# A row of mask biases in the head of a fused cross-attention, self-attention and FFN block: computed by VectorE in place of GpSimd

### Which function is being tuned?

```python
x = rmsnorm(hidden_states, norm_w)
q = (x @ wq.T).reshape(B, L, NH, HD)
k = (memory_tokens @ wk.T).reshape(B, M, NH, HD)
v = (memory_tokens @ wv.T).reshape(B, M, NH, HD)
attn = jnp.einsum('blhd,bmhd->bhlm', q, k) * scale
attn = jnp.where(memory_mask[:, None, None, :], attn, -jnp.inf)
attn = jax.nn.softmax(attn, axis=-1)
...
x = x + _L0_xattn_ref(_layernorm(x), ctx_2048, mask_BxS2_bk0, ...)
x = x + _L0_attn_ref(_layernorm(x), ...)    # causal self-attention, ternary weights
x = x + _L0_ffn_ref(_layernorm(x), ...)     # gated FFN, quantized
```

### Which lines change?

The instruction that makes `mrow`, with its wait for the mask's load, leaves GpSimd's program, where it stood ahead of the first `cTl`, and goes into VectorE's, between the normalization of the first query tile (`hn`) and the first low part (`wkTl`). Its operation, its operands and its signal stay the same.

```diff
             pool.wait_ge(L_tab, 16)
             q_root(0)
-            pool.wait_ge(L_mask, 16)
-            g.tensor_scalar(mrow[:, :], mask8[:, :], 1.0, -NEG, ALU.subtract, ALU.mult).then_inc(W_mb, 1)
             ct_lo(0, 0)
             ct_lo(0, 1)
...
             q_stats(0)
             q_norm(0)
+            dve.wait_ge(L_mask, 16)
+            v.tensor_scalar(mrow[:, :], mask8[:, :], 1.0, -NEG, ALU.subtract, ALU.mult).then_inc(W_mb, 1)
             dve.wait_ge(W_hi, 1)
             low(wkT[1][:, :, :], wraw[:, 0, :, :], wkT[0][:, :, :]).then_inc(W_lo, 1)
```

### What does the profiler show before the change?

How to read it: one execution, slowest core, us unless ns; L and a number is a source line. 1 busy time by engine, 2 the same in 40 slices (tenths; PEclk the granted TensorE clock), 3 DMA queues, 4 the chain that set the end, 5 groups by cost and what they waited for, 6 DMA issues and landing times. The chain is left out here.

```text
span 531.2 us, 20547 instructions
## 1 busy us (share of the span) xinstructions
PE 514.5 (97%) x7212; PEld 424.5 (80%) x7212; DVE 427.4 (80%) x1411; ACT 413.2 (78%) x1148; POOL 294.8 (55%) x519
## 2 busy tenths in 40 slices
PE   7899999999999999999999998999999999997997
PEld 6687887888887888788888877888887888776776
DVE  2487676897979798889979795888978986988975
ACT  4798988888889888888888895888888888682321
POOL 4525846666483847475674835575573838262410
PEclk9999999999999999999999998999999999998999
DMA  8553334132222324142332324142331221101000
GB/s 245 194 156 119 101 83 105 43 101 73 76 81 72 104 49 126 38 103 58 97 79 79 77 72 104 33 104 62 94 81 51 77 62 53 44 8 29 23 11 11
DMA packets 42804, 42.20 MB, mean 79 GB/s; under 512 B 16080, under 2 KB 33488, under 8 KB 42704
## 3 DMA queue, kind: packets, MB, share of 16 engines
q1 hardware_dynamic: 42704, 40.90, 28.4%
HBM read 38.13 MB, written 2.75 MB: 77 GB/s over the span
## 5 line engine op out<-in xcount | busy, mean ns | idle before, releaser
L1079 ACT ACTIVATE pr<-sm,nb 128x257 f32<-128x257 f32 x256 | 129.1, 508 | 7.5 <-DVE nb L1324 7.3
L1324 DVE CUSTOM_DVE_ANT_0 sm<-x_ps,mbias 128x257 f32<-128x257 f32 x256 | 102.0, 418 | 14.2 <-PE x_ps L1669 12.7
L850 POOL TENSOR_TENSOR cTl<-cx,cTh 128x512 fp32r<-128x512 f32 x64 | 81.5, 1291 | 14.9 <-ACT cTh L968 14.7
L1679 PE MATMUL x_ps<-tab,pr 128*128 128x128 f32 x512 | 71.0, 275 | 1.7 <-ACT pr L1079 1.5
L968 ACT ACTIVATE pt<-x_ps 128x512 f32<-128x512 f32 x112 | 64.6, 596 | 2.0 <-PE x_ps L1679 2.0
L856 POOL TENSOR_SCALAR rv<-mv 128x1 f32<-128x1 f32 x32 | 6.6, 206 | 107.4 <-DVE mv L1185 93.7
L1679 PEld LDWEIGHTS x_ps<-tab,pr 128*128 128x128 f32 x512 | 57.3, 141 | 5.9 <-ACT pr L1079 2.5
L858 POOL TENSOR_TENSOR sr<-sv,halfneg 128x20 f32<-128x20 f32 x16 | 57.3, 3583 | 1.3
L1549 PE MATMUL x_ps<-wvTh,cTh 128*128 128x256 f32 x256 | 57.6, 306 | 0.0
L1549 PE MATMUL x_ps<-wvTl,cTh 128*128 128x256 f32 x256 | 51.3, 282 | 0.0
L1549 PE MATMUL x_ps<-wvTh,cTl 128*128 128x256 f32 x256 | 51.3, 282 | 0.0
(11 more groups left out here) (210 smaller groups left out, 1291.4 us busy)
## 6 DMA issues: line engine op xcount, KB each, us to landing
cx<-in_ctx SPq DMA_DIRECT2D x64, 256.0 KB, 3.6
mbias<-mask_bias SPq DMA_DIRECT2D x64, 128.5 KB, 3.6
xq<-in_x SPq DMA_DIRECT2D x16, 128.0 KB, 2.3
xr<-in_x SPq DMA_DIRECT2D x16, 128.0 KB, 2.8
vx<-end_values SPq DMA_DIRECT2D x64, 32.0 KB, 2.4
wraw<-self_values SPq DMA_DIRECT2D x64, 32.0 KB, 2.1
out<-prep SPq DMA_DIRECT2D x16, 128.0 KB, 2.1
fraw<-in_L_ffn_w SPq DMA_DIRECT2D x2, 704.0 KB, 8.2
```

Of the source, the lines that this page charges most:

```text
L850: g.tensor_tensor(cT[1][:, :, b % BT, :], cx[:, b % BT, :, :], cT[0][:, :, b % BT, :].bitcast(F32), ALU.subtract).then_inc(A_ctl, 1)
L1079: sc.activation(pr[:, b % 2, gr, :], sm[:, b % 2, gr, :], ACT.Exp, bias=nb[:, n:n + 1], scale=-1.0, accum_out=st[:, 0, b, gr:gr + 1]).then ...
L1324: v.tensor_tensor_reduce(out=sm[:, b % 2, gr, :], in0=xb(f"S{b}", gr)[:, 0:LK], in1=mbias[:, b, :], scale=1.0, scalar=0.1 * NEG, op0=ALU.a ...
L1679: last = tr(xb(f"PT{b}{c}")[:, gr * P:(gr + 1) * P], pr[:, b % 2, gr, c * P:(c + 1) * P], ident)
```

### How fast was the old version?

| | before |
|---|---|
| Median of 3 runs | 530.54 us (528.8 to 530.58) |
| Profiled execution: its time, its span | 533.01 us, 531.2 us |
| TensorE matmul busy | 514.5 us (97%) |
| VectorE busy | 427.4 us (80%) |
| ScalarE busy | 413.2 us (78%) |
| GpSimd busy | 294.8 us (55%) |
| Mean granted TensorE clock | 0.994 |

### What happened to the run time?

The edit hardly moved the run time (+0.37%).

| | before | after |
|---|---|---|
| Median, 19 runs each | 529.38 us (527.15 to 530.59) | 531.76 us (528.67 to 535.08) |
| Ratio after to before | | 1.0037, 95% interval 1.002 to 1.0055 |
| Profiled execution: time, span | 533.01, 531.2 us | 530.63, 528.7 us |

The kernel is slower by 0.37%. The time of 531.76 us lies just inside the upper edge of the range (531.8), but a slightly faster kernel had been forecast. The two profiled executions stand the other way round, the one after the change being the shorter: single executions of one kernel spread over 3 to 6 us.

A forecast was written before the change was run, and what follows sets the result against it. The prediction took TensorE, busy for 97% of the span, as the bound. A head saving of about 0.55 us, with 0.3 to 0.9 us lasting to the end, gave 529.9 us, range 527.6 to 531.8.

The forecast's parts named there:

- The store of the row and VectorE's load: In the head, `mrow` takes 0.41 us in VectorE's 2.28 us idle stretch, delaying nothing; its store leaves 0.7 us earlier.
- The contention of `wkTl`: On VectorE in the head, `wkTl` runs beside `cTl` and ends at 9.4 us in place of 8.8.
- The saving in the head: TensorE's product with `cTl` starts near 9.8 us in place of 10.35, saving about 0.55 us of a 0.96 us wait.
- Most of it should last to the end.: With TensorE nearly full after the head, 0.3 to 0.9 us of 530 is saved at the end, about 0.1%.
- its other side: In the sixteen tiles, two or three added waits like the 0.96 us one give about 533.5 us; chance of slower 0.07.
- Less than the runs before differ among themselves.: For the whole kernel, the saving of 0.3 to 0.9 us is below the spread of the runs before.

### Why was the prediction wrong?

The forecast was 529.9 us, about half a microsecond faster than before; the kernel measured 531.76 against 529.38 us, 0.37% slower.

**The main cause.** What costs time is not that VectorE computes the row, but that GpSimd's first `cTl` starts about 1 us earlier and runs beside VectorE's `wkTl` (or beside `mrow`, which then holds `wkTl` up). The comparison is by the span times the mean granted clock, which leaves out the time that TensorE's stretches at 1.2 in place of 2.4 GHz are put at. The kernel before had 525.89 us there (95 runs, standard error 0.15) and the changed one 526.89 us (31 runs, 0.23): a loss of 1.0 us, 0.2%, with a standard error of 0.3. With the row left on GpSimd but moved behind the first `cTl`, which starts `cTl` early without giving VectorE anything, it was 526.66 us (24 runs, 0.28). With the change kept but `cTl` held until `wkTl` was done it was 525.65 us (12 runs, 0.36), and with the row computed on VectorE in addition and `cTl` left late it was 525.99 us (12 runs, 0.51). The last of these alone is too wide to decide (0.9 us below the changed kernel, with a standard error of 0.6); the one with `cTl` held is 1.2 us below it (0.4). All seven sets with a late first `cTl` lie at 525.3 to 526.0 us, all six with an early one at 526.6 us or more. That the early start costs is shown, together with the meeting that comes with it: no run has the one without the other. By which later waits it costs is not shown.

**The store of the row and VectorE's load.** The prediction let `mrow` fall into an idle stretch of VectorE and delay it by nothing, at 0.41 us from an instruction of like size. Where no `cTl` was ahead of it, it took 0.28 to 0.29 us, so the idle stretch could hold it. But in the profiled execution it met the `cTl` and took 1.21 us, and `wkTl` started at 9.08 in place of 8.15 us; the store of the row left at 9.18 us in place of 8.74, where 0.7 us earlier had been forecast. In a second execution, in which the mask landed earlier, it did leave earlier, at 7.63 us, and that execution was no shorter for it (527.0 us by the span times the mean granted clock). That step looked at VectorE's idle time, and not at what else ran at that moment. The early `cTl` was itself the change's doing.

**The contention of `wkTl`.** The prediction let `wkTl` run beside `cTl`, take longer for it and end at 9.4 us. This mechanism was right, and its size nearly: `wkTl` beside `cTl` takes 1.35 us against 0.69 alone. Counted from the start of ScalarE's first `cTh`, as executions differ by some tenths in that, the estimate is 2.42 us; it measured 2.52 us, and 2.73 us in the profiled execution, where `mrow` was held in its place. `cTl` itself took 1.28 us there, where the forecast had kept the 1.51 us from before. The Trainium skill ("SBUF — State Buffer", section "Who interferes with whom") says that a VectorE instruction with two SBUF inputs, or a `tensor_scalar` in one of the modes that use both ports, contends with a GpSimd instruction that reads SBUF, and that the one which comes second waits until the first is through. The traces agree for `cTl`: 0.1 to 0.5 us ahead, it kept its 1.27 to 1.28 us, and the later `mrow` and `wkTl` ended about 0.15 and 0.55 us after it. They don't for GpSimd's own `mrow`, which reads SBUF too: in the kernel before, `wkTl` started at 8.15 us, when that `mrow` had still 0.56 us to go, and kept its 0.69 us (0.69 to 0.72 us in three further traces). No run shows in which mode VectorE's `mrow` ran.

**The saving in the head.** Of the forecast 0.55 us about 0.2 us came in the profiled execution: TensorE's product with `cTl` started at 10.15 us in place of 10.35. Counted from the start of ScalarE's first `cTh` it was 3.12 us in place of 3.37, and 2.92 us in four executions of kernels with an early `cTl` where `mrow` on VectorE did not meet it, so that most of the forecast came there. TensorE's wait for `cTl` was only traded for one for `wkTl`: 1.02 us for 0.96.

**"Most of it should last to the end."** This is the step that failed and set the sign. The prediction had no reason for it but that TensorE is nearly full; in place of a gain of 0.3 to 0.9 us (the upper bound was more than the 0.55 us of the head) the kernel lost 1.0 us (526.89 against 525.89 us). The head's gain was still there at 20 us: TensorE started its second product of the scores at 20.05 us in place of 20.39. By 25 us the changed kernel stood 0.5 us behind: TensorE waited 2.35 us there in place of 1.50, behind two context loads that were issued half a microsecond earlier (18.64 against 19.15 us) and landed half a microsecond later (22.86 against 22.34 us). Traces with an early first `cTl` have 2.35 to 3.33 us of this wait, five of five. Of those with a late one two have 0.76 and 1.50 us, and one has 3.85 us, in an execution whose first loads were late. A fourth has 0.48 us, but there TensorE came 1.4 us later than before, after a stretch at 1.2 GHz. (Two kernels that issue these loads 3 to 4 us earlier have no such wait and are left out.)

**What stays open.** That this wait makes the loss is not shown. The execution of the kernel before with 3.85 us of it was not a long one (525.9 us by the span times the clock), and where the two loads were issued earlier and the wait was gone, the changed kernel still had 526.68 us, against 525.34 us for the kernel before with the same loads. In the two profiled executions all that is lost near 25 us is given back by 46 us: the kernel before waits 1.21 us there, the changed one 0.17, and it is 0.5 us ahead again. Two waits of 0.8 to 1.0 us near 70 and 76 us stand in three of six traces with an early `cTl` and in one of five with a late one, and one of about 0.3 us near 480 us in three of six and in none of five. With so few traces such waits can't be added up to 1.0 us. It is open, too, why the kernel was 1.5 us slower still (528.37 us) with `mrow` on VectorE behind its three low parts. A late store of the row alone does not explain it: with `mrow` on GpSimd behind the first `cTl` the store left about as late (10.69 against 10.52 us), at 526.66 us. The prediction had named later waits that fall differently, and more meetings of GpSimd and VectorE, as its other side, at 533.5 us. The sign of that was right, and its size three times the loss; that added waits of this kind made the loss is not shown.

**"Less than the runs before differ among themselves."** So it is: of the 2.4 us between the two medians 1.0 us is left over all sets. The rest is within what sets of runs differ by: 529.38 us is the lowest of five medians of the kernel before (529.38 to 530.37), and the changed kernel had 530.88 us in its second set. The unchanged kernel, compared with itself, came out at 0.9973 (0.9953 to 0.9993), nearly all of it by the clock (525.98 against 526.01 us by the span times the clock).

### What carries over to other kernels?

Work that moves off a busy engine releases what stood behind it, and the released instruction can meet another engine's: price the moved instruction and the released one both beside whatever runs at the new moment. A wait that ends sooner on one input is worth only the distance to the next input; here `wkTl`, itself made late, was done at 9.8 us, where `cTl` had been done at 10.3 before. And a gain at the start of a long pipeline is not yet a gain at its end: what the later waits make of it has to be measured. For differences under half a per cent, run the unchanged kernel against itself, and compare means of many runs, with and without the share of the lower clock, before explaining anything by a single pair of traces.

### What did the runs show of the hardware that was not expected?

The same `tensor_scalar` of 64x257 bytes into float32 took 0.28 to 0.29 us on VectorE where no GpSimd instruction was ahead of it, and 1.21 and 1.35 us beside a GpSimd subtraction that was already running; the profile counts the time in which it is held as busy time of VectorE. GpSimd's version took 1.11 us beside a `wkTl` that started after it, and 1.44 us where it started behind a running one. One GpSimd instruction started a microsecond earlier, with no work added, cost this 530 us kernel 1.0 us (526.89 against 525.89 us), although TensorE was further on at 20 us than before (20.05 against 20.39 us). And what TensorE lost at 1.2 in place of 2.4 GHz was not lost in full: over 95 runs of the kernel before, the span grew by 0.5 us with each us of it, and in the trace in which TensorE came to its second product of the scores 1.4 us later, at 21.79 us after a stretch at 1.2 GHz, its next long wait was 0.48 us in place of 1.50.
